# Layer 1 in passes of 5, 6 and 5 result tiles, with the first pass's support work done for two tiles at a time

## The chip, the cores and the metric

The kernel runs on one core of one Trainium2 chip. The metric is the device time of one execution in microseconds. The core has five engines that run side by side and signal one another by semaphores: PE (TensorE, the matrix products), DVE (VectorE), ACT (ScalarE), POOL (GpSimd) and SP (SyncE, which issues most of the transfers). Each engine works through its own list of instructions in order. An instruction with a wait holds back all that stands behind it on its engine.

## The reference

Two layers of a graph network over 2048 nodes with 512 features each, adjacency `adj` of 2048 x 2048. Cut to what matters:

```python
h = max(layernorm(x), 0)
# layer 1
xq = round(min(h / act_alpha, 1) * 15)                    # 4-bit activations
wq = quantised, normalised weight                         # 512 x 512
support = relu(xq @ wq * scale)
q = round(min(support / act_alpha2, 1) * 15)
x = x + (adj @ q) * scale2
# layer 2
h = max(layernorm(x), 0)
A = (adj + adj.T) / 2 + eye ; dinv = rowsum(A) ** -0.5
x = x + adj @ (dinv[:, None] * A * dinv[None, :]) @ h
```

## The kernel before

**Tiles.** x, q and the result are cut into 16 tiles of 128 rows; "tile t" is rows 128t to 128t + 127. Layer 1's large product runs over 16 *steps* (the 128 rows of the transposed adjacency that belong to tile k) and collects result tiles in PSUM banks of 128 x 512. Eight banks don't hold 16 results, so the steps are run three times, in three *passes* (`CHUNKS` 0 to 2), over 6, 5 and 5 result tiles. Layer 2 has two more passes of 8 tiles (`CHUNKS` 3 and 4), and then fourteen blocks of a product by Strassen's scheme (L1508). Result tile t of layer 1 lies in bank t modulo 8.

**A step.** The adjacency is fp32 and is split into a high part (`split_hi`, ScalarE, L606) and a low part (`split_lo`, VectorE, L870); a step of layer 1 (`step`, L1405) is two products a result tile, high and low. `sum_rows` (ScalarE, L614) adds up rows of `adj` for the degrees. Two places for split weights are used in the first pass, three in the second and third (`places`); `weights_used` counts steps that PE has finished and frees a place. SP's loads run four steps ahead, into the ring `stage_t` and `stage_a`.

**The first pass.** While its steps run, the kernel also makes q, tile by tile, one tile's chain being: statistics of x (`stats_x`, VectorE, L803 and L812), the scale and bias (`norm_x`, POOL, four small operations), normalise (`normalise_x`, ScalarE, L559), clip and round (`clip_x`, `round_x`, VectorE, L822 and L830), four transposes (`transpose_x`, PE, L1352) into the bank `turned`, their copy to SBUF (`copy_turned`, L857), four products with the quantised weight (`support_product`, PE, L1363) into the bank `support`, relu (`relu_support`, ScalarE, L575), clip and round (`clip_support`, `round_support`, VectorE, L836 and L842), and then step t can run. PE's list in this pass is written as slots (`slot0`): step s, support product of tile s + 2, transposes of tile s + 3. ScalarE's and VectorE's lists have slots of their own. Part of each is a hardware loop (`Fori`), the rest is written out.

**Between passes.** A result bank is read out by `add_x` (VectorE, L895), which adds the scaled result to x. The first step of a pass waits for the banks that it takes over (`tile_read`). The order of `add_x` and `split_lo` on VectorE at that place is written out by hand.

Of the kernel before, what the change touches and what calls it, by code (L numbers as in the profile page):

```python
# [30 lines left out]
P = 128  # L31
# [7 lines left out]
CHUNKS = [(0, 6), (6, 5), (11, 5), (0, 8), (8, 8)]  # L39
# [14 lines left out]
BANKS = 8  # L54


def quantised_gnn_block(nc, x, adj, adj_t, weight, scalars, x_t, out_t):
# [13 lines left out]
    with ExitStack() as ctx:  # L71
# [60 lines left out]
        turned = bank[:, 6, :].bitcast(BF16)  # L132
        support = bank[:, 7, :]
# [102 lines left out]
        def places(c, k):  # L236


            if c not in (1, 2):
                return w_hi[:, k % 2, :], w_lo[:, k % 2, :]  # L240
            width = CHUNKS[c][1] * P
            at = (0, 2, 1)[(T * (c - 1) + k) % 3] * width
            return tuple(w[:, :, :].rearrange("p b i -> p (b i)")[:, at:at + width] for w in (w_hi, w_lo))
# [308 lines left out]
        def _(act):  # L552
# [9 lines left out]
            def copy_turned(n, j):  # L562
                t = 4 * n + j
                act.wait_ge(turned_ready, t + 1)
                if not isinstance(n, int) or t >= 2:
                    act.wait_ge(support_done, t - 1)
                nc.scalar.activation(xq_t[:, j % 2, :, :].rearrange("p c r -> p (c r)"), turned[:, 0:D],
                                     ACT.Copy).then_inc(xq_t_ready, 1)

            def relu_support(n, j):  # L570
# [4 lines left out]
                nc.scalar.activation(sup[:, j % 2, :], support, ACT.Relu, scale=cst[:, 1:2]).then_inc(sup_ready, 1)  # L575

            def split_hi(c, n, j):
# [8 lines left out]
                if c == 1 and 4 * n + j >= 3:  # L586
                    act.wait_ge(weights_used, T - 1 + 4 * n + j - 2)
                elif c == 1 and j >= 1:
                    act.wait_ge(tile_done, tiles_before[1])
                elif c == 2 and 4 * n + j == 2:  # L590
                    act.wait_ge(tile_done, tiles_before[2])
                elif c == 2:
                    act.wait_ge(weights_used, (T - 1) * 2 + 4 * n + j - (1 if 4 * n + j < 2 else 2))
                elif not isinstance(n, int) or n > 0 or j >= 2:
# [11 lines left out]
                nc.scalar.activation(places(c, 4 * n + j if c in (1, 2) else j)[0][:, :tiles * P],  # L606
# [58 lines left out]
            def slot0(n, j):  # L665
                static = isinstance(n, int)
                s = 4 * n + j if static else None
                split_hi_here = not static or s + 1 < T
                if split_hi_here:
                    split_hi(0, *ahead(n, j, 1))  # L670
                    relu_support(*ahead(n, j, 1))
                if not static or s + 4 < T:
                    normalise_x(*ahead(n, j, 4))
                if split_hi_here:
                    sum_rows(0, *ahead(n, j, 1))


# [31 lines left out]
            with act.Fori(0, 2) as n:  # L709
                for j in range(4):  # L710
                    slot0(*ahead(n, j, 3))
            for s in range(11, T):
                slot0(s // 4, s % 4)
# [86 lines left out]
        def _(dve):  # L800
# [52 lines left out]
            def copy_turned(n, j):  # L853
# [4 lines left out]
                                      turned[:, 0:D]).then_inc(xq_t_ready, 1)  # L858

            def split_lo(c, n, j):  # L860
# [8 lines left out]
                hi, lo = places(c, 4 * n + j if c in (1, 2) else j)  # L869
# [144 lines left out]
            def slot0(n, j):  # L1014
                static = isinstance(n, int)
                s = 4 * n + j if static else None
                if not static or s + 2 < T:
                    copy_turned(*ahead(n, j, 2))
                if not static or s + 3 < T:
                    clip_x(*ahead(n, j, 3))  # L1020
                if not static or s + 1 < T:
                    split_lo(0, *ahead(n, j, 1))
                    clip_support(*ahead(n, j, 1))
                if not static or s + 3 < T:
                    round_x(*ahead(n, j, 3))
                if not static or s + 1 < T:
                    round_support(*ahead(n, j, 1))
                if not static or s + 5 < T:
                    stats_x(*ahead(n, j, 5))

# [26 lines left out]
            with dve.Fori(0, 2) as n:  # L1057
                for j in range(4):
                    slot0(*ahead(n, j, 3))
            for s in range(11, T):  # L1060
                slot0(s // 4, s % 4)

# [8 lines left out]
            add_x(5)  # L1071
# [5 lines left out]
            for k in range(8, T):  # L1077
                split_lo(1, k // 4, k % 4)
                if k % 2:
# [31 lines left out]
            add_x(10)  # L1111
            stats_x1(6, 0)
            split_lo(2, 0, 3)
# [231 lines left out]
        def _(pe):  # L1345
            def transpose_x(n, j):
                t = 4 * n + j
                pe.wait_ge(xq_ready, t + 1)
                if not isinstance(n, int) or t >= 1:
                    pe.wait_ge(xq_t_ready, t)  # L1350
                for i in range(KC):
                    last = nc.tensor.transpose(turned[:, i * P:(i + 1) * P], xq[:, j % 2, i * P:(i + 1) * P], ident[:])  # L1352
                last.then_inc(turned_ready, 1)

            def support_product(n, j, second_half=False):
                t = 4 * n + j
                pe.wait_ge(xq_t_ready, t + 1)
                if not isinstance(n, int) or t >= 1:
                    pe.wait_ge(sup_ready, t)
                for i in range(KC):  # L1360
                    if second_half and i == HALF:
                        pe.wait_ge(wgt_done, 1)
                    last = nc.tensor.matmul(support, xq_t[:, j % 2, i, :], wgt_q[:, i, :], start=(i == 0),  # L1363
# [194 lines left out]
```

## Time and profile before

| | |
|---|---|
| median of 3 runs | 484.27 us (484.16 to 484.41) |
| the profiled execution | 484.05 us, of which the span of its instructions is 482.1 us |
| PE busy | 472.7 us, 98% of the span |
| VectorE busy | 348.7 us, 72% |
| ScalarE busy | 246.8 us, 51% |
| POOL busy | 85.6 us, 18% |
| granted TensorE clock | 1.000 of full speed |

The first pass's steps run from 18.03 to 79.63 us. In rows of the timeline the first number is the start, the second how long the instruction took; matmuls are pipelined, so the distance from one start to the next is what a product costs PE, not its duration. The square brackets at the end of a row give the idle time of the engine ahead of it, and what ended that.

### The profile page before, as it was taken

How to read it: one execution, taken by the hardware profiler on the slowest of the kernel's cores; microseconds unless marked ns; L12 is line 12 of the kernel's file. 1: busy time of each engine (PE TensorE's matmuls, PEld its weight loads, DVE VectorE, ACT ScalarE, POOL GpSimd, SP SyncE). 2: the span in 40 equal slices, each digit the busy share in tenths (PEclk: the TensorE clock that was granted, in tenths of full speed). 3: DMA queues.
4: the chain of work that ended last, by engine and by line, in shares of the span. 5: the costliest groups of instructions: out<-in, count | busy, mean ns of one | idle time of the engine just before them, and what ended most of it. 6: DMA issues, size and time to landing. Idle time of an engine off the chain costs nothing.

```text
span 482.1 us, 6405 instructions
## 1 busy us (share of the span) xinstructions
PE 472.7 (98%) x2117; PEld 378.2 (78%) x2123; DVE 348.7 (72%) x497; ACT 246.8 (51%) x389; POOL 85.6 (18%) x155
## 2 busy tenths in 40 slices
PE   6899999999999999999999999999999999999997
PEld 2466667888888888888888888888888888888886
DVE  6998887557777966665767765439988858857685
ACT  4797787786698555532231231116685333354430
POOL 4545520131520320000000000002500200403400
PEclk9999999999999999999999999999999999999999
DMA  8996568999999455556555666737994796999984
GB/s 284 345 303 257 193 206 255 338 375 243 332 291 329 139 205 182 175 200 206 202 177 181 204 208 196 232 131 199 190 245 127 177 263 238 221 268 215 284 185 162
DMA packets 45832, 110.41 MB, mean 229 GB/s; under 512 B 4208, under 2 KB 6512, under 8 KB 45808
## 3 DMA queue, kind: packets, MB, share of 16 engines
q1 hardware_dynamic: 38992, 97.40, 60.5%
q0 software_dynamic: 6528, 12.58, 14.8%
q8 instruction: 12, 0.20, 0.2%
q10 hardware_dynamic: 288, 0.13, 0.1%
q14 instruction: 12, 0.10, 0.1%
HBM read 105.91 MB, written 4.19 MB: 228 GB/s over the span
## 4 chain that ended last, share of the span: by engine, by line
PE 95%; DVE 2%; DMA 1%; issue 0%; SPq 0%; ACT 0%; DVEq 0%
PE bank L1405 60%; PE bank L1508 31%; PE bank L1363 3%; DMA wgt<-in_weight 1%; PE bank L1352 1%; PE bank L1376 1%; DVE bn L803 1%; SPq L318 0%; DVE x_sb L1334 0%; DVE xq L830 0%; DVE y L822 0%; DVE wgt L999 0%; DVE wst L962 0%; DVE wgt_q L1010 0%; DVE wgt L1007 0%
## 5 line engine op out<-in xcount | busy, mean ns | idle before, releaser
L1405 PE MATMUL bank<-moving,w_hi 128*128 (+1 forms) x762 | 256.6, 391 | 0.1
L1405 PE MATMUL bank<-moving,w_lo 128*128 128x512 f32 (+1 forms) x506 | 197.1, 389 | 0.0
L1405 PEld LDWEIGHTS bank<-moving,w_hi 128*128 128x128 f32 x762 | 143.0, 188 | 30.6 <-issue 0.4
L870 DVE TENSOR_TENSOR w_lo<-stage_t,w_hi 128x640 fp32r<-128x640 f32 (+2 forms) x78 | 78.4, 1005 | 80.2 <-ACT w_hi L606 80.2
L606 ACT ACTIVATE w_hi<-stage_t 128x640 fp32r<-128x640 f32 (+2 forms) x78 | 68.6, 880 | 121.6 <-PE bank L1405 113.9
L1405 PEld LDWEIGHTS bank<-moving,w_lo 128*128 128x128 f32 x506 | 95.0, 188 | 19.4
L1508 PE MATMUL bank<-w_hi,moving 128*128 128x512 f32 x300 | 92.4, 389 | 0.0
L1508 PEld LDWEIGHTS bank<-w_hi,moving 128*128 128x128 f32 x300 | 56.2, 188 | 11.8 <-DVE w_lo L944 0.2
L1508 PE MATMUL bank<-w_lo,moving 128*128 128x512 f32 x150 | 58.4, 389 | 0.0
L1508 PE MATMUL bank<-third_hi,moving 128*128 128x512 f32 x144 | 44.4, 389 | 0.0
L504 POOL DMA_DIRECT2D stage_a<-in_adj_t x8 | 10.7, 1343 | 177.5 <-DMA stage_a<-in_adj_t 153.6
L658 ACT ACTIVATE w_hi<-stage_a 128x1024 fp32r<-128x1024 f32 x20 | 21.2, 1062 | 33.9 <-PE bank L1508 25.1
L614 ACT ACTIVATE stage_a<-stage_a 128x768 f32<-128x768 f32 (+2 forms) x48 | 36.6, 762 | 1.7 <-DMA stage_a<-in_adj 1.7
L944 DVE TENSOR_TENSOR w_lo<-stage_a,w_hi 128x1024 fp32r<-128x1024 f32 x20 | 24.5, 1225 | 17.3 <-ACT w_hi L658 17.3
L885 DVE TENSOR_TENSOR stage_t<-stage_t,stage_a 128x1024 f32<-128x1024 f32 x30 | 36.5, 1218 | 0.0
L1508 PEld LDWEIGHTS bank<-w_lo,moving 128*128 128x128 f32 x150 | 28.2, 188 | 5.8
L1508 PEld LDWEIGHTS bank<-third_hi,moving 128*128 128x128 f32 x144 | 27.0, 188 | 5.6
L658 ACT ACTIVATE w_hi<-stage_t 128x1024 fp32r<-128x1024 f32 x18 | 19.1, 1059 | 20.5 <-PE bank L1508 20.5
L1508 PE MATMUL bank<-third_lo,moving 128*128 128x512 f32 x72 | 28.0, 389 | 0.0
L944 DVE TENSOR_TENSOR w_lo<-stage_t,w_hi 128x1024 fp32r<-128x1024 f32 x18 | 22.0, 1224 | 7.0 <-ACT w_hi L658 6.9
L504 POOL DMA_DIRECT2D stage_t<-in_adj_t x12 | 16.3, 1451 | 49.3 <-DVE third_lo L944 43.2
L658 ACT ACTIVATE third_hi<-stage_t 128x1024 fp32r<-128x1024 f32 x10 | 10.6, 1061 | 14.7 <-PE bank L1508 12.3
(134 smaller groups left out, 456.8 us busy)
## 6 DMA issues: line engine op xcount, KB each, us to landing
stage_t<-in_adj_t SPq DMA_DIRECT2D x38, 512.0 KB, 3.8
stage_a<-in_adj SPq DMA_DIRECT2D x30, 512.0 KB, 4.9
stage_a<-in_adj_t SPq DMA_DIRECT2D x28, 512.0 KB, 5.4
stage_t<-in_adj_t SPq DMA_DIRECT2D x32, 320.0 KB, 5.6
stage_a<-in_adj SPq DMA_DIRECT2D x16, 448.0 KB, 6.3
stage_t<-in_adj_t SPq DMA_DIRECT2D x16, 384.0 KB, 5.2
stage_a<-in_adj SPq DMA_DIRECT2D x16, 384.0 KB, 5.4
stage_t<-in_adj_t POOLq DMA_DIRECT2D x12, 512.0 KB, 11.1
```

The lines of the kernel that those rows point to most:

```text
L504: pool.dma_start(pair_of(block, p).rearrange("p (e i) -> p e i", e=2), quarter(k_half, i_half, c, p), accum_op=ALU.add).then_inc(signal, 16)
L606: nc.scalar.activation(places(c, 4 * n + j if c in (1, 2) else j)[0][:, :tiles * P], from_transpose(c, n, j)[:, :tiles * P], ACT.Copy, **s ...
L614: nc.scalar.activation(stage_a[:, j, :tiles * P], stage_a[:, j, :tiles * P], ACT.Copy, accum_out=parts[:, 3 + c, bass.ds(4 * n + j, 1)]).t ...
L658: nc.scalar.activation(parts_of(PAIRS * u + p)[0], pair_of(UNITS[u][0], p), ACT.Copy).then_inc(block_hi, 1)
L803: nc.vector.bn_stats(bn0[:, j, :], x_sb[:, 4 * n + j, :]).then_inc(bn0_done, 1)
L870: nc.vector.tensor_tensor(lo[:, first:cols], from_transpose(c, n, j)[:, first:cols], hi[:, first:cols].bitcast(F32), ALU.subtract).then_in ...
L885: nc.vector.tensor_tensor(both, both, stage_a[:, j, :], ALU.add).then_inc(sym_added, 1)
L944: nc.vector.tensor_tensor(lo, pair_of(UNITS[u][0], p), hi.bitcast(F32), ALU.subtract).then_inc(block_lo, 1)
L1352: last = nc.tensor.transpose(turned[:, i * P:(i + 1) * P], xq[:, j % 2, i * P:(i + 1) * P], ident[:])
L1363: last = nc.tensor.matmul(support, xq_t[:, j % 2, i, :], wgt_q[:, i, :], start=(i == 0), stop=(i == KC - 1))
L1405: mm = nc.tensor.matmul(bank[:, t % BANKS, :], w[:, i * P:(i + 1) * P], mov, start=(first and m == 0), stop=(last and m == len(passes) - 1))
L1508: mm = nc.tensor.matmul(bank[:, 2 * (u % 4) + m, :], w, mov, start=(k == 0 and i == 0), stop=(k == 7 and i == 2))
```

## The change

The first pass takes 5 result tiles, the second 6. In the first pass the support products, and the transposes, are made for two tiles in a row from step 4 on: PE's list is step k, support products of k + 2 and k + 3, transposes of k + 4 and k + 5, step k + 1. There are two support banks (5 and 7); the two transposed tiles share bank 6 and are copied out in one instruction of 1024 columns. ScalarE's and VectorE's lists of the pass are rearranged by pairs and written out, without loops. The second pass has two places for split weights of 768 columns, the third pass three places in a new sequence (`THIRDS`). The additions at the start of the third pass are those of tiles 5 and 6, then 7 and 8, then 9 and 10, each pair behind one low split; before it was 6 and 7, 8 and 9, 10.

```diff
-CHUNKS = [(0, 6), (6, 5), (11, 5), (0, 8), (8, 8)]
+CHUNKS = [(0, 5), (5, 6), (11, 5), (0, 8), (8, 8)]
+THIRDS = [0, 2, 1] * 4 + [0, 1, 0, 2]
...
-        turned = bank[:, 6, :].bitcast(BF16)
-        support = bank[:, 7, :]
+        turned = [bank[:, 6, :].bitcast(BF16)[:, b * D:(b + 1) * D] for b in range(2)]
+        both_turned = bank[:, 6, :].bitcast(BF16)
+        support = [bank[:, 7, :], bank[:, 5, :]]
...
-            if c not in (1, 2):
+            if c != 2:
                 return w_hi[:, k % 2, :], w_lo[:, k % 2, :]
...
+                if c == 2 and j + 4 * n >= 3:
+                    k = 4 * n + j
+                    act.wait_ge(weights_used, (T - 1) * 2 + max(b for b in range(k) if THIRDS[b] == THIRDS[k]) + 1)
+                elif c != 2 and (not isinstance(n, int) or n > 0 or j >= 2):
                     act.wait_ge(weights_used, (T - 1) * c + 4 * n + j - 1)
                 elif c > 0 and j == 0:
                     act.wait_ge(weights_used, (T - 1) * c)
...
+            for t in range(6, T, 2):
+                split_hi(0, *ahead(0, t, 0))
+                relu_support(*ahead(0, t, 0))
+                relu_support(*ahead(0, t, 1))
+                if t + 4 < T:
+                    normalise_x(*ahead(0, t, 4))
+                sum_rows(0, *ahead(0, t, 0))
+                split_hi(0, *ahead(0, t, 1))
+                if t + 5 < T:
+                    normalise_x(*ahead(0, t, 5))
+                sum_rows(0, *ahead(0, t, 1))
...
+            def copy_two(t):
+                dve.wait_ge(turned_ready, t + 2)
+                dve.wait_ge(support_done, t)
+                nc.vector.tensor_copy(xq_t[:, :, :, :].rearrange("p b c r -> p (b c r)"), both_turned).then_inc(xq_t_ready, 2)
...
+            stats_x(2, 0)
+            quantise_x(1, 3)
+            split_lo(0, 1, 1)
+            quantise_support(1, 1)
+            copy_two(6)
+            stats_x(2, 1)
+            quantise_x(2, 0)
+            stats_x(2, 2)
+            quantise_x(2, 1)
+            stats_x(2, 3)
+            for t in range(6, T, 2):
+                split_lo(0, *ahead(0, t, 0))
+                quantise_support(*ahead(0, t, 0))
+                if t + 2 < T:
+                    copy_two(t + 2)
+                quantise_support(*ahead(0, t, 1))
+                if t + 4 < T:
+                    quantise_x(*ahead(0, t, 4))
+                split_lo(0, *ahead(0, t, 1))
+                if t + 5 < T:
+                    quantise_x(*ahead(0, t, 5))
+                for b in (6, 7):
+                    if t + b < T:
+                        stats_x(*ahead(0, t, b))
...
             split_lo(2, 0, 0)
-            for t in range(6, 8):
+            for t in range(5, 7):
                 add_x(t)
             split_lo(2, 0, 1)
-            for t in range(8, 10):
+            for t in range(7, 9):
                 add_x(t)
             split_lo(2, 0, 2)
+            add_x(9)
             add_x(10)
...
-            with pe.Fori(0, 2) as n:
-                for j in range(4):
-                    slot0(*ahead(n, j, 2))
-            for s in range(10, T):
-                slot0(s // 4, s % 4, last=(s == T - 1))
+            step(0, 2, 0)
+            support_product(1, 0)
+            transpose_x(1, 1)
+            step(0, 3, 1)
+            support_product(1, 1)
+            transpose_x(1, 2)
+            transpose_x(1, 3, second=True)
+            for k in range(4, T, 2):
+                step(0, k, 0)
+                for t in (k + 2, k + 3):
+                    if t < T:
+                        support_product(t // 4, t % 4)
+                for t in (k + 4, k + 5):
+                    if t < T:
+                        transpose_x(t // 4, t % 4, second=(t == k + 5))
+                step(0, k + 1, 1, last=(k + 1 == T - 1))
```

PE's list before, one slot of the first pass, from the last product of a step to the first of the next (the line numbers are those of the kernel before):

```order
L1405 MATMUL bank<-moving,w_lo 128x512
L1363 MATMUL bank<-wgt_q,xq_t 128x512 [waits sup_ready,xq_t_ready]
L1363 MATMUL bank<-wgt_q,xq_t 128x512 x3
L1348 REGISTER_ALU
L1352 MATMUL bank<-ident,xq 128x128 [waits xq_t_ready,xq_ready]
L1352 MATMUL bank<-ident,xq 128x128 x3
L1405 ISA [waits q_ready,lo_ready]
L1405 MATMUL bank<-moving,w_hi 128x512
```

and after, from the end of step 4 to the start of step 5 (here L1421 is the step, L1379 the support product and L1368 the transposes):

```order
L1421 MATMUL bank<-moving,w_lo 128x512
L1379 MATMUL bank<-wgt_q,xq_t 128x512 [waits sup_ready,xq_t_ready]
L1379 MATMUL bank<-wgt_q,xq_t 128x512 x3
L1379 MATMUL bank<-wgt_q,xq_t 128x512 [waits sup_ready,xq_t_ready]
L1379 MATMUL bank<-wgt_q,xq_t 128x512 x3
L1368 MATMUL bank<-ident,xq 128x128 [waits xq_t_ready,xq_ready]
L1368 MATMUL bank<-ident,xq 128x128 x3
L1368 MATMUL bank<-ident,xq 128x128 [waits xq_ready]
L1368 MATMUL bank<-ident,xq 128x128 x3
L1421 MATMUL bank<-moving,w_hi 128x512 [waits q_ready,lo_ready]
```

The transposes that stand here are those of tiles 8 and 9; before, tile 8's stood behind step 5 and tile 9's behind step 6.

VectorE's list before, from the statistics of tile 8 to those of tile 9:

```order
L803 BN_STATS bn0<-x_sb 128x6
...
L812 BN_AGGR mv0<-bn0 128x2 [waits bn0_done]
L857 COPY xq_t<-bank 128x512 [waits support_done,turned_ready]
L821 REGISTER_ALU
L822 TENSOR_SCALAR y0<-y0,cst 128x512 [waits y_ready]
L870 TENSOR_TENSOR w_lo<-stage_t,w_hi 128x768 [waits hi_ready]
L836 TENSOR_SCALAR sup<-sup,cst 128x512 [waits sup_ready]
L830 TENSOR_SCALAR xq<-y0 128x512 [waits y_clipped,turned_ready]
L842 ISA [waits sup_clipped]
L842 TENSOR_SCALAR moving<-sup 128x512
L803 ISA [waits x_loaded1]
L803 BN_STATS bn0<-x_sb 128x6
```

and after, the same stretch and what follows it (here L806 and L815 are the statistics, L825 and L833 clip and round x, L878 the low split, L839 and L845 clip and round the support, L866 the copy of two tiles):

```order
L806 BN_STATS bn0<-x_sb 128x6 [waits x_loaded0]
L815 BN_AGGR mv0<-bn0 128x2 [waits norm0_ready,bn0_done]
L825 TENSOR_SCALAR y0<-y0,cst 128x512 [waits y_ready]
L833 TENSOR_SCALAR xq<-y0 128x512 [waits y_clipped,turned_ready]
L878 TENSOR_TENSOR w_lo<-stage_t,w_hi 128x640 [waits hi_ready]
L839 TENSOR_SCALAR sup<-sup,cst 128x512 [waits sup_ready]
L845 TENSOR_SCALAR moving<-sup 128x512 [waits sup_clipped]
L866 COPY xq_t<-bank 128x1024 [waits support_done,turned_ready]
L806 BN_STATS bn0<-x_sb 128x6 [waits x_loaded1]
L815 BN_AGGR mv0<-bn0 128x2 [waits norm0_ready,bn0_done]
L825 TENSOR_SCALAR y0<-y0,cst 128x512 [waits y_ready]
L833 TENSOR_SCALAR xq<-y0 128x512 [waits y_clipped,turned_ready]
```

Before, the copy between two statistics was that of tile 6 alone, and tile 7 was clipped and rounded around the split and the support of tile 5. After, tile 7 is clipped and rounded in one piece ahead of the split of step 5, and the copy of tiles 6 and 7, which waits for the transposes of both, stands ahead of the statistics of tile 9.

## Rows read from the trace of the kernel before

**Rows 1.** page, busy time by engine, and the chain that ended last

```profile
PE 472.7 (98%) x2117; PEld 378.2 (78%) x2123; DVE 348.7 (72%) x497; ACT 246.8 (51%) x389; POOL 85.6 (18%) x155
...
PE 95%; DVE 2%; DMA 1%; issue 0%; SPq 0%; ACT 0%; DVEq 0%
```

**Rows 2.** timeline, PE, a slot of the first pass: start us, us, engine, line

```profile
33.47 1.04 PE L1363 MATMUL bank<-wgt_q,xq_t 128*128 128x512 bf16 x4
34.34 0.39 PE L1352 MATMUL bank<-ident,xq 128*128 128x128 bf16 x4
34.54 0.47 PE L1405 MATMUL bank<-moving,w_hi 128*128 x1
34.85 0.39 PE L1405 MATMUL bank<-moving,w_lo 128*128 x1
...
37.39 1.04 PE L1363 MATMUL bank<-wgt_q,xq_t 128*128 128x512 bf16 x4
```

**Rows 3.** timeline, PE, the head of its loop in the first pass

```profile
42.18 0.39 PE L1352 MATMUL bank<-ident,xq 128*128 128x128 bf16 x4
42.59 0.49 PE L1405 MATMUL bank<-moving,w_hi 128*128 x1
```

**Rows 4.** timeline, VectorE, a slot of the first pass

```profile
33.44 0.42 DVE L830 TENSOR_SCALAR xq<-y 128x512 bf16<-128x512 f32 x1
...
34.11 0.68 DVE L803 BATCH_NORM_STATS2 bn<-x_sb 128x6 f32 x1
34.94 0.18 DVE L812 BATCH_NORM_AGGREGATE mv<-bn 128x2 f32<-128x6 f32 x1
35.04 0.42 DVE L857 COPY xq_t<-bank 128x512 bf16<-128x512 bf16 x1
35.38 0.48 DVE L822 TENSOR_SCALAR y<-y,cst 128x512 f32<-128x512 f32 x1
35.89 0.96 DVE L870 TENSOR_TENSOR w_lo<-stage_t,w_hi 128x768 fp32r<-128x768 f32 x1
```

**Rows 5.** timeline, VectorE, the end of the first pass

```profile
63.10 0.18 DVE L812 BATCH_NORM_AGGREGATE mv<-bn 128x2 f32<-128x6 f32 x1 [0.15 <-DVE bn L803]
...
71.85 0.48 DVE L836 TENSOR_SCALAR sup<-sup,cst 128x512 f32<-128x512 f32 x1
72.37 0.43 DVE L842 TENSOR_SCALAR moving<-sup 128x512 fp32r<-128x512 f32 x1
```

**Rows 6.** timeline, ScalarE, the same slots of the first pass

```profile
33.39 0.81 ACT L559 ACTIVATE y<-x_sb,bias,rstd 128x512 f32 x1 [0.68 <-POOL bias L459]
...
34.94 0.83 ACT L606 ACTIVATE w_hi<-stage_t 128x768 fp32r<-128x768 f32 x1
...
37.50 0.82 ACT L559 ACTIVATE y<-x_sb,bias,rstd 128x512 f32 x1 [1.07 <-POOL bias L459]
...
65.39 0.81 ACT L559 ACTIVATE y<-x_sb,bias,rstd 128x512 f32<-128x512 f32 x1 [0.50 <-POOL bias L459]
```

**Rows 7.** timeline, all engines, from the first pass to the second

```profile
79.41 0.39 PE L1405 MATMUL bank<-moving,w_lo 128*128 128x512 f32 x1
...
79.89 0.74 ACT L606 ACTIVATE w_hi<-stage_t 128x640 fp32r<-128x640 f32 x1 [0.95 <-PE bank L1405]
...
80.76 0.82 DVE L870 TENSOR_TENSOR w_lo<-stage_t,w_hi 128x640 fp32r<-128x640 f32 x1
...
81.50 1.41 DVE L895 SCALAR_TENSOR_TENSOR x_sb<-bank,cst,x_sb 128x512 f32<-128x512 f32 x2
...
81.90 0.39 PE L1405 MATMUL bank<-moving,w_hi 128*128 128x512 f32 x1
```

**Rows 8.** busy time by engine in two stretches, granted clock, DMA share, GB/s

```profile
38.50:50.00 11.50, 11.34 (x56) 7.97 (x56) 9.99 (x24) 8.45 (x18) 6.40 (x12) 1.00 0.60 219
90.00:114.00 24.00, 24.00 (x107) 19.87 (x107) 12.88 (x21) 18.68 (x43) 5.80 (x16) 1.00 1.01 358
```

**Rows 9.** timeline, PE, the start of the kernel

```profile
2.56 4.46 PE L1416 MATMUL bank<-two_i,ident 128*128 128x512 bf16 x12 [2.56 <-POOL two_i L439]
```

More of the change, by code:

```diff
@@ L574, in relu_support @@
                     act.wait_ge(q_ready, t - 1)
-                nc.scalar.activation(sup[:, j % 2, :], support, ACT.Relu, scale=cst[:, 1:2]).then_inc(sup_ready, 1)
+                nc.scalar.activation(sup[:, j % 2, :], support[j % 2], ACT.Relu, scale=cst[:, 1:2]).then_inc(sup_ready, 1)
             def split_hi(c, n, j):
@@ L708, in _ @@
             sum_rows(0, 0, 3)
-            with act.Fori(0, 2) as n:
-                for j in range(4):
-                    slot0(*ahead(n, j, 3))
-            for s in range(11, T):
-                slot0(s // 4, s % 4)
+            split_hi(0, 1, 0)
+            relu_support(1, 0)
+            normalise_x(1, 3)
+            sum_rows(0, 1, 0)
+            split_hi(0, 1, 1)
+            relu_support(1, 1)
+            normalise_x(2, 0)
+            sum_rows(0, 1, 1)
+            normalise_x(2, 1)
+            for t in range(6, T, 2):
[9 more added lines that the diff above has]
+                sum_rows(0, *ahead(0, t, 1))
             for k in range(T):
@@ L1056, in _ @@
             stats_x(1, 3)
[L1057 to L1061, printed above, removed]
+            copy_turned(1, 1)
+            clip_x(1, 2)
+            split_lo(0, 1, 0)
+            clip_support(1, 0)
+            round_x(1, 2)
+            round_support(1, 0)
+            stats_x(2, 0)
[22 more added lines that the diff above has]
+                        stats_x(*ahead(0, t, b))
             split_lo(1, 0, 0)
@@ L1078, in _ @@
                 split_lo(1, k // 4, k % 4)
-                if k % 2:
+                if k % 2 and k < T - 1:
                     stats_x1(k // 2 - 2, k // 2 % 2)
@@ L1345, in _, with transpose_x @@
         def _(pe):
-            def transpose_x(n, j):
+            def transpose_x(n, j, second=False):
                 t = 4 * n + j
                 pe.wait_ge(xq_ready, t + 1)
-                if not isinstance(n, int) or t >= 1:
+                if t >= 1 and not second:
                     pe.wait_ge(xq_t_ready, t)
                 for i in range(KC):
-                    last = nc.tensor.transpose(turned[:, i * P:(i + 1) * P], xq[:, j % 2, i * P:(i + 1) * P], ident[:])
+                    last = nc.tensor.transpose(turned[j % 2][:, i * P:(i + 1) * P], xq[:, j % 2, i * P:(i + 1) * P], ident[:])
                 last.then_inc(turned_ready, 1)
@@ L1362, in support_product @@
                         pe.wait_ge(wgt_done, 1)
-                    last = nc.tensor.matmul(support, xq_t[:, j % 2, i, :], wgt_q[:, i, :], start=(i == 0),
+                    last = nc.tensor.matmul(support[j % 2], xq_t[:, j % 2, i, :], wgt_q[:, i, :], start=(i == 0),
                                             stop=(i == KC - 1))
@@ L1392, in step @@
                     pe.wait_ge(z_ready, k + 1)
[L1393 removed]
+                hi, lo = places(c, k if c == 2 else parity)
                 if layer == 1:
@@ L1443, in _ @@
             keep_busy(2)
-            def slot0(n, j, last=False):
-                static = isinstance(n, int)
-                s = 4 * n + j if static else None
-                step(0, 4 * n + j, j % 2, last=last)
-                if not static or s + 2 < T:
-                    support_product(*ahead(n, j, 2))
-                if not static or s + 3 < T:
-                    transpose_x(*ahead(n, j, 3))
             support_product(0, 1)
@@ L1475, in _ @@
                     for k in range(1, T):
-                        step(c, k, 0, last=(k == T - 1))
+                        step(c, k, k % 2, last=(k == T - 1))
                     continue
```

58 lines of the change are left out of this document (10 added, 48 removed).

## The prediction

> **What bounds the kernel now.** I read the page's busy shares and its chain first: PE is busy 98% of the span and holds 95% of the chain that ended last [rows 1]. So every wait of PE is paid in full, nothing behind it can win it back, and the question is only what PE does and where it waits. The change touches the layer-1 passes, so next I read PE's timeline in the first pass. A regular slot there is: one support product of four products (33.47 to 34.34, 0.87 us), four transposes (to 34.54, 0.20 us), and a step of twelve products, whose first takes 0.31 us and the other eleven (34.85 to 37.39) 0.231 us each [rows 2]. That is 3.92 us a slot with no gap. Few slots have one; the largest is at the head of PE's loop, 0.41 us instead of 0.20 from the transposes to the step (42.18 to 42.59) [rows 3]. Then I read VectorE in the same stretch: two roundings in 0.67 us (33.44 to 34.11), statistics 0.83 us to their aggregate and 0.10 us more, a copy of four transposes 0.34 us (35.04 to 35.38), the low split of a 768-wide row 0.96 us [rows 4]. The rows of x are late rather than early: tile 6 is rounded by 33.44 + 0.42 = 33.86, and PE turns it at 34.34; that is a lead of only 0.5 us [rows 2, 4].
>
> **The change, part by part.** Sums go against the profiled execution, 484.05 us (span 482.1 us and 1.95 us around it); the median of the runs is 484.27 us, 0.2 us more.
>
> *Products moved.* Sixteen steps lose two products each, and the sixteen steps of the second pass get them: 32 products of 0.231 us leave, 32 of 0.227 us come (79.41 to 81.90 is eleven products) [rows 2, 7]. Gain 0.1 us.
>
> *Fewer changes of kind.* The first step product after transposes costs 0.31 instead of 0.23 us [rows 2]. Before, steps 2 to 14 (13 of them) come after support work; after, steps 2, 3, 4, 5, 7, 9, 11 and 13. Five fewer at 0.08 us: gain 0.4 us.
>
> *Gaps that go.* PE's loop is written out now, so the gap of 0.21 us at its head goes [rows 3]; an estimate for the smaller ones after it is as much again. Gain 0.4 us, bounds 0 and 0.8. Together the gains are 0.9 us, bounds 0.5 and 1.3.
>
> *The second support bank and the wider copy.* The second bank lifts a wait that PE does not show. The copy of 1024 columns is not in the trace: at least the 0.34 us of the 512-wide one, at most two of them, 0.68 us [rows 4]. I take 0.62 us, near the upper end, since twice as many columns pass.
>
> *Transposes ahead of the step.* This is the costly part. Before, the transposes of tile 9 stand behind step 6. After, they stand behind step 4 and ahead of step 5, on an engine that runs in order; so with the transposes of tile 9, steps 5, 6 and all that follows wait for the rounded row of tile 9. I follow the rows in the clock of the old trace.
>
> (a) Tile 6. Steps 0 to 3 are eight products shorter, so PE could be at its transposes at 34.34 - 8 x 0.23 = 32.5. VectorE rounds it only 0.14 us earlier than before, because the split ahead of it is 640 wide (0.82 instead of 0.96 us [rows 4, 7]): 33.7, and 33.8 at PE. Loss 1.3 us, bounds 0.6 and 1.6.
>
> (b) Tile 7, now directly behind, from 34.0. VectorE, after rounding tile 6 at 33.3 to 33.7, rounds a support row (0.34), takes the statistics of tile 8 (0.93), clips tile 7 and rounds it. A clip and a rounding that depends on it take 0.52 + 0.43 us (71.85 to the end at 72.80) [rows 5]: 33.65 + 0.34 + 0.93 + 0.95 = 35.9. Its normalised row was there from 33.39 + 0.81 = 34.2 [rows 6], so it is VectorE's order that holds it. PE goes on at 36.0. Loss 2.0 us, bounds 1.5 and 2.3.
>
> (c) Tile 9. PE: transposes of 7 to 36.2, step 4 with 0.31 + 9 x 0.23 = 2.4, two support products 1.74, transposes of 8 0.2: at the transposes of 9 by 40.5. VectorE, from 35.9: low split of step 5 (0.74; its high half is ready by 34.94 + 0.83 [rows 6]) 36.6, clip and round a support row (0.86) 37.5, the wide copy 38.1. Only then come the statistics of tile 9, whose aggregate starts at 38.95. From there the scale goes through POOL to ScalarE: an aggregate that starts at 34.94 lets ScalarE normalise at 37.50, 2.56 us later; near the end of the pass it was 2.29 us (63.10 to 65.39) [rows 4, 5, 6]. So: normalise 41.5, ready 42.3, clip and round 43.3, PE 43.4. Loss 2.9 us; with the quick POOL row and 0.5 us less on VectorE 2.2, with slow ones 3.4.
>
> (d) The pairs after that. Per pair VectorE has two splits (1.48), four clips and roundings with a dependent wait (4 x 0.90, so 3.6), the wide copy (0.62) and two statistics (1.86): 7.6 us. PE has 20 products (4.6), two support products (1.74), eight transposes (0.4) and one slow first product (0.1): 6.8 us. Where before VectorE lay beside PE with room, it is now the longer one by 0.8 us, in the two pairs that still take statistics (steps 6 and 8). Some of it is absorbed by what VectorE did during (c). I take 1.1 us, bounds 0 and 1.8.
>
> (e) From the second pass to the third. Bank 7 (tile 15) must be read out by the addition of tile 7. Before, that addition stands ahead of the second low split of the pass; now it stands behind it, and that split's high half waits for the whole second pass, since its place lies over the last weights. The same sequence stands in the old trace at the end of the first pass: last product starts at 79.41, ScalarE splits at 79.89, VectorE from 80.76, two additions in the 1.41 us from 81.50, of which the first is over at about 82.25 [rows 7], 82.35 at PE. The ninth product of the next step would start 9 x 0.227 us after 79.41, at 81.45. Loss 0.9 us, bounds 0.5 and 1.0.
>
> (f) Weight places in the second pass: two instead of three. From the end of a step to the next low half ready is 79.41 + 0.23 to 80.76 + 0.82 + 0.1 in [rows 7], 2.04 us, plus 0.1 us for each of the two wider splits: 2.25 us, under the 12 x 0.227 = 2.72 us of a step. Cost nothing while ScalarE and VectorE are free at that time; if the loads lag, rival 3.
>
> Sum: -0.9 + 1.3 + 2.0 + 2.9 + 1.1 + 0.9 = +7.3 us, so 491.35 us; I say 491.3. With all low ends and the largest gains, -1.3 + 0.6 + 1.5 + 2.2 + 0 + 0.5 = +3.5, 487.6 us. With all high ends, -0.5 + 1.6 + 2.3 + 3.4 + 1.8 + 1.0 = +9.6, 493.7 us.
>
> **Rivals.**
> 1. *The rows of x are not what limits the new order.* If tile 9 is rounded by 40.5 and tile 7 by 34.0, PE runs through, (a) to (d) fall away and the gains stay. For it: PE hardly waits in the pass now, and VectorE is busy 10.0 of 11.5 us [rows 8], not all of it. Against: the lead of 0.5 us, and the order of (c), in which tile 9's statistics follow a copy that itself follows the transposes of tile 7. It decides from the point where the chain of (c) is 2.9 us shorter than its rows. Time: 484.05 - 0.9 and up to 0.9 for (e), 483.1 to 484.1 us. Chance 8%, half of it faster by more than 0.2%.
> 2. *POOL and VectorE are quicker when PE stalls.* POOL's part of (c) was 2.29 to 2.56 us with VectorE busy beside it. If it falls to half while VectorE idles, (c) costs 1.6 us and (d) little: 487 to 488.5 us. Chance 15%.
> 3. *Two weight places are too few.* In the second pass the DMA engines are full now (1.01, 358 GB/s [rows 8]). A row sum of ScalarE that waits for its load delays the next split, which with three places cost nothing. Beyond 0.45 us of slack (2.72 - 2.25) each such wait is PE's: 0.2 us in most of 14 steps is 2 to 3 us more, 493.5 us. Against: with six tiles a step moves 832 KB in 2.72 us instead of 768 KB in 2.27 us, which is less per time. Chance 8%.
> 4. *The clock falls in the stalls.* The granted clock is 1.00 in every stretch of the old trace [rows 8], but PE has no gap of 2.9 us there. The twelve filler products at the very start took 4.46 us [rows 9], against 12 x 0.218 = 2.6 at the later rate of the support products: a cold start cost 1.9 us. One fall would give 493.1 us. The Trainium skill ("TensorE: Matmul & The Clock Gate", "Part 1: The HAM clock gate") says that an idle TensorE is gated down to 1.2 GHz and gets 2.4 GHz back after sustained work; no run here shows that after a gap of this length. Chance 7%.
>
> **How the numbers follow.** The sum as worked out has 62%, with its own range of 489.4 to 492.8 us. A measurement of this kernel tells 0.2% (1 us) from no change. Only rival 1 can end at or below that: faster 4%, the same 4%, slower 92%. The range for 8 in 10 takes in rival 2 and part of 3 and 4 and leaves out rival 1: 487.0 to 493.6 us.
>
> **What would show it.** PE's timeline of the new kernel should have a gap of about 2 us ahead of the transposes of tile 7 and one of about 3 us ahead of those of tile 9, both released by VectorE's rounding of x; then gaps of about half a microsecond ahead of steps 8 and 10, released by the rounding of a support row; one of 0.9 us in the first step of the third pass, released by an addition; and no gaps in the second pass. From the end of the second pass on, each stage should take what it took. The prediction is wrong if PE runs through the first pass (rival 1), if the granted clock shows a stretch at the lower level (rival 4), or if the time lies in the second pass (rival 3).

## The result, and the profile after

The changed kernel takes **490.77 us** (median of 4 runs, 490.22 to 491.66); the kernel before took 484.24 us beside it (4 runs, 484.16 to 484.41). The ratio is 1.0138, with a 95% interval of 1.0126 to 1.0150: slower by 6.5 us. The profiled execution took 491.66 us, with a span of 489.9 us; the longest of the four.

The page's busy shares and chain answer to [rows 1]:

```profile
PE 475.4 (97%) x2123; PEld 379.2 (77%) x2123; DVE 349.1 (71%) x492; ACT 247.2 (50%) x389; POOL 80.6 (16%) x155
...
PE 90%; DVE 1%; POOL 0%; issue 0%; ACT 0%; POOLq 0%; DVEq 0%; ACTq 0%
```

PE still bounds the kernel, but its part of the chain fell from 95% to 90%. The waits of PE from 16 to 200 us (line, engine waited for: us in total, times, longest) say where other engines came in:

```profile
PE bank L1368 <- DVE xq L833: 4.8, 4, 2.2
PE bank L1421 <- DVE x_sb L903: 0.7, 1, 0.7
PE bank L1379 <- ACT xq_t L572: 0.4, 2, 0.3
```

Most of it, 4.8 of 5.9 us, is transposes that wait for the rounding of x. PE's timeline from tile 6 on, to be held against the slot of [rows 2]:

```profile
33.71 0.40 PE L1368 MATMUL bank<-ident,xq 128*128 128x128 bf16 x4
35.87 0.40 PE L1368 MATMUL bank<-ident,xq 128*128 128x128 bf16 x4 [1.76 <-DVE xq L833]
...
40.21 0.39 PE L1368 MATMUL bank<-ident,xq 128*128 128x128 bf16 x4
42.79 0.40 PE L1368 MATMUL bank<-ident,xq 128*128 128x128 bf16 x4 [2.19 <-DVE xq L833]
...
43.67 0.63 PE L1421 MATMUL bank<-moving,w_hi 128*128 128x512 f32 x1
44.10 0.63 PE L1421 MATMUL bank<-moving,w_lo 128*128 128x512 f32 x1
...
46.66 0.46 PE L1421 MATMUL bank<-moving,w_lo 128*128 128x512 f32 x1
46.95 0.39 PE L1421 MATMUL bank<-moving,w_hi 128*128 128x512 f32 x1
```

The rows are the transposes of tiles 6, 7, 8 and 9. From 33.71 to 35.87 is 2.16 us, of which four transposes take 0.20: a gap of 1.96 us. From 40.21 to 42.79 the gap is 2.38 us. Then something that no step of the old trace has: products of step 5 that start 0.43 us apart instead of 0.23. The table by stretch (length, busy time of PE, PEld, VectorE, ScalarE, POOL, granted clock, DMA share, GB/s), which answers to [rows 8], says why:

```profile
33.00:43.10 10.10, 6.15 (x39) 3.73 (x38) 8.45 (x20) 6.80 (x14) 5.11 (x13) 1.00 0.82 312
43.10:47.00 3.90, 3.90 (x13) 3.05 (x12) 3.70 (x9) 1.98 (x4) 1.83 (x4) 0.56 0.26 74
47.00:78.00 31.00, 31.00 (x155) 22.30 (x154) 23.62 (x49) 24.79 (x52) 5.74 (x16) 1.00 0.71 218
```

The granted clock fell to its lower level, 1.2 GHz, behind the gap; from 43.67 to 46.66 us it is 0.50. The chain of waits ahead of the gap of tile 9 (start, us, what) is the one that the prediction walked through:

```profile
38.08 0.60 DVE bn L806
...
38.81 0.19 DVE mv L815
...
39.15 0.27 POOL eps L453
...
39.48 0.83 POOL rstd L455
...
40.38 0.19 POOL mean_rstd L461
...
40.65 0.20 POOL bias L464
...
40.87 0.82 ACT y L564
...
41.72 0.50 DVE y L825
...
42.31 0.44 DVE xq L833
...
42.79 0.40 PE bank L1368 x4
```

Statistics on VectorE, four operations on POOL, normalise on ScalarE, clip and round on VectorE, and PE idles through most of it. And at the start of the third pass, against the boundary in [rows 7]:

```profile
124.18 1.40 DVE L903 SCALAR_TENSOR_TENSOR x_sb<-bank,cst,x_sb 128x512 f32<-128x512 f32 x2
...
124.98 0.50 PE L1421 MATMUL bank<-moving,w_hi 128*128 128x512 f32 x1 [0.69 <-DVE x_sb L903]
```

The product that takes over bank 7 starts 1.08 us after the one ahead of it instead of 0.23. In the second pass PE has no wait; its products start at most 0.34 us apart.

One more thing must be known before times of two profiles are set side by side. The first pass does not begin at the same time in every execution: a load of the weight at the very start lands sooner or later. In the changed kernel's profile VectorE waits for it, and the first product of step 0 starts at 18.44 us, against 18.03 in the old kernel's:

```profile
6.06 0.69 DVE L970 BATCH_NORM_STATS2 wst<-wgt 128x6 f32<-128x512 f32 x1 [0.72 <-DMA wgt<-in_weight]
...
18.44 1.51 PE L1392 MATMUL bank<-moving,w_hi 128*128 128x512 f32 x5
```

Over the profiles of all runs that product starts between 17.45 and 19.20 us. So the 0.41 us between these two starts are no more than executions differ by, whatever the change.

### The profile page after: what moved, and what is told of

It is laid out like the page before. It is cut to its first block, busy times and chain, and to the rows that moved or that the text cites. A ratio compares the mean times of both kernels' runs of the same rounds, so it can differ in the third digit from the quotient of the medians.

```text
span 489.9 us, 6298 instructions
## 1 busy us (share of the span) xinstructions
PE 475.4 (97%) x2123; PEld 379.2 (77%) x2123; DVE 349.1 (71%) x492; ACT 247.2 (50%) x389; POOL 80.6 (16%) x155
## 4 chain that ended last, share of the span: by engine, by line
PE 90%; DVE 1%; POOL 0%; issue 0%; ACT 0%; POOLq 0%; DVEq 0%; ACTq 0%
PE bank L1421 57%; PE bank L1525 31%; PE bank L1379 1%; PE bank L1368 0%; DVE x_sb L1350 0%; POOL rstd L455 0%; DVE w_lo L878 0%; ACT y L564 0%; DVE x_sb L903 0%; DVE bn L806 0%; DVE y L825 0%; DVE xq L833 0%; DVE x_sb L1356 0%; DVE x_sb L1352 0%; ACT w_hi L606 0%
## 5 line engine op out<-in xcount | busy, mean ns | idle before, releaser
L1421 PE MATMUL bank<-moving,w_hi 128*128 128x512 f32 (+1 forms) x763 | 258.0, 392 | 0.8 <-DVE x_sb L903 0.7
L1421 PE MATMUL bank<-moving,w_lo 128*128 128x512 f32 (+1 forms) x507 | 198.4, 391 | 0.0
L1421 PEld LDWEIGHTS bank<-moving,w_hi 128*128 128x128 f32 x763 | 143.8, 189 | 32.9 <-DVE w_lo L878 1.5
L878 DVE TENSOR_TENSOR w_lo<-stage_t,w_hi 128x640 fp32r<-128x640 f32 (+2 forms) x78 | 78.2, 1002 | 88.7 <-ACT w_hi L606 88.6
L1421 PEld LDWEIGHTS bank<-moving,w_lo 128*128 128x128 f32 x507 | 95.8, 189 | 19.5
```

Source lines behind the costliest of these rows:

```text
L878: nc.vector.tensor_tensor(lo[:, first:cols], from_transpose(c, n, j)[:, first:cols], hi[:, first:cols].bitcast(F32), ALU.subtract).then_in ...
L1421: mm = nc.tensor.matmul(bank[:, t % BANKS, :], w[:, i * P:(i + 1) * P], mov, start=(first and m == 0), stop=(last and m == len(passes) - 1))
```

## The experiments

Two theories stood at the start. One: VectorE delivers the rows of x and of the support too late, wherever PE's list asks for them. The other, the prediction's: the loss is made by the *place* of the second transposes, ahead of step k + 1 on an engine that runs in order. Later a third came up, a circle through several engines. All intervals below are of the ratio to the kernel before, measured beside each run.

**Products that fill PE's two gaps.** 16 and 20 products of 256 columns on constant data stand where PE would wait for tiles 7 and 9:

```diff
+            def fill_gap(products):
+                for _ in range(products):
+                    nc.tensor.matmul(bank[:, 6, D // 2:], ident[:], filler[:, 0:D // 2], start=True, stop=True)
...
+            fill_gap(16)
             transpose_x(1, 3, second=True)
...
+                    if t == 9:
+                        fill_gap(20)
```

> The changed kernel with 36 filler products of 256 columns (16 ahead of the transposes of tile 7, 20 ahead of those of tile 9), so that PE doesn't stand idle in its two long gaps; they write a free half of the transposes' bank. Changed kernel: 490.77 us, 490.22 to 491.66 over its runs; the run of 490.22 is the one with a granted clock of 1.000 throughout. Theory 'the clock falls because PE was idle, and the slow stretch hides part of VectorE's lag': the granted clock is 1.000, all runs lie within 0.3 us of 490.2, and gaps of about 0.5 us ahead of steps 8 and 10 come up that the profiled run of the changed kernel didn't have. Rival 'the slow stretch is paid in full': 491.66 - 1.85 = 489.8 at the profiled run's place, about 488.9 by the median. Rival 'the fall has nothing to do with the gaps': the same spread of 1.4 us, clock below 1.000 in most runs.

Measured: 490.51 us (490.36 to 490.79), 1.0133 (1.0118 to 1.0149), beside 490.22 to 491.66 without the fillers. The granted clock was 0.999 or 1.000 in all four executions, and now PE waits where the prediction had put its term (d) and the changed kernel's profile showed next to nothing:

```profile
52.41 0.47 PE L1421 MATMUL bank<-moving,w_hi 128*128 128x512 f32 x1 [0.34 <-DVE moving L845]
```

The step starts 0.73 us behind the product ahead of it; step 10 shows 0.74. So each pair costs half a microsecond, and in the changed kernel's profile the stretch at the lower clock had hidden it: while PE was slow, VectorE got ahead. The profiles of the next two experiments and of the one with the early addition, in which the clock did not fall either, show the same two waits. Clock or pairs, PE pays about the same.

**The second transposes moved behind step k + 1.** PE's order is step k, two support products, transposes of k + 4, step k + 1, transposes of k + 5:

```diff
-                for t in (k + 4, k + 5):
-                    if t < T:
-                        transpose_x(t // 4, t % 4, second=(t == k + 5))
+                if k + 4 < T:
+                    transpose_x((k + 4) // 4, (k + 4) % 4)
                 step(0, k + 1, 1, last=(k + 1 == T - 1))
+                if k + 5 < T:
+                    transpose_x((k + 5) // 4, (k + 5) % 4, second=True)
```

> The changed kernel with the second tile's transposes of each pair moved on PE from ahead of step k+1 to behind it, from step 4 on. Theory PE (the loss of 2.4 us ahead of tile 9's transposes comes from where they stand in PE's list): that gap goes, no clock fall, 487.9 to 488.4 us. Theory VectorE (its list and its amount of work set the pace, since step 6's low split and support row stand on it behind the rounding of tile 9): the wait moves to step 6, whose support row is late by 2 us or more, and the time stays within 0.4 us of the changed kernel's undisturbed 490.2 us.

Measured: 490.59 us (490.25 to 493.13), 1.0153 (1.0133 to 1.0174): no gain. The gap ahead of tile 9 is gone, and one of the same size stands at the next step, of 2.6 us from the transposes to it:

```profile
42.20 0.40 PE L1368 MATMUL bank<-ident,xq 128*128 128x128 bf16 x4
44.77 0.47 PE L1421 MATMUL bank<-moving,w_hi 128*128 128x512 f32 x1 [2.18 <-DVE moving L845]
```

The support row of step 6, for which PE now waits, stands on VectorE behind the rounding of tile 9. PE's order does not make the loss; the theory of the place falls. What PE waits for comes at its own time.

**The statistics of tile 9 one low split earlier.** On VectorE they move from behind the copy of two tiles to a place ahead of step 5's low split:

```diff
+            stats_x(2, 1)
             split_lo(0, 1, 1)
             quantise_support(1, 1)
             copy_two(6)
-            stats_x(2, 1)
```

> The changed kernel with the statistics of tile 9 moved on VectorE ahead of the low split of step 5 (from behind the copy of two transposed tiles), so 2 us earlier. Theory VectorE's order: tile 9 is ready about 2 us earlier, the copy and so the support product of tile 6 0.5 us later; the gap ahead of tile 9's transposes falls from 2.4 to about 0.3 us and no clock fall: 488.5 to 489.0 us. Theory POOL/ScalarE (the scale's way through POOL is the long part whenever it starts): gap of 1.5 us or more left, 489.7 or more.

Measured: 489.45 us (489.20 to 489.57), 1.0108 (1.0092 to 1.0123), less gain than the 488.5 to 489.0 us expected. Tile 9's transposes start 1.01 us behind those of tile 8, a gap of 0.8 instead of 2.4 us; part of it came back, as a wait of the support products for the wide copy (0.3 us at 38.85) and as the waits of steps 8 and 10 (half a microsecond each). VectorE's order is a cause, but of about 1 us of the 6.5.

**The division 5, 6, 5 alone**, in the old order of slots, without pairs, second bank or wide copy:

```diff
-CHUNKS = [(0, 6), (6, 5), (11, 5), (0, 8), (8, 8)]
+CHUNKS = [(0, 5), (5, 6), (11, 5), (0, 8), (8, 8)]
```

(with the weight places and additions of the changed kernel).

> The passes of 5, 6 and 5 result tiles alone: weight places and additions of the changed kernel, but the old order by slots on PE, ScalarE and VectorE in the first pass, one support bank, copies of one tile. Theory VectorE: a slot of PE is 3.46 us now, VectorE's work for a tile 3.5 and more, so nearly every slot has small waits for x or support rows, and with the 0.9 us at the third pass the kernel takes 488.0 to 489.6 us: most of the loss comes from the 5-6-5 division, not from the pairs. Theory PE (the transposes ahead of the step are the loss): with the old order the first pass runs through, and only the 0.9 us of the third pass are lost: 484.3 to 485.3 us.

Measured: 489.11 us (488.82 to 489.87), 1.0106 (1.0090 to 1.0121). So about 5 of the 6.5 us belong to the division, and the pairs add 1.1 to 1.7 us to it. PE's own work in a slot of five tiles is 0.87 + 0.20 + 0.31 + 9 x 0.231 = 3.46 us by [rows 2]. The slots are longer: the transposes of two slots in a row start at 48.62 and 52.50, 3.88 us, and over the eight slots from tile 7 to tile 15 (37.09 to 67.65) the mean is 3.82 us.

**An addition ahead of the second low split of the third pass.** Bank 7 is read out as early as before the change:

```diff
             split_lo(2, 0, 0)
-            for t in range(5, 7):
+            for t in range(5, 8):
                 add_x(t)
             split_lo(2, 0, 1)
-            for t in range(7, 9):
-                add_x(t)
+            add_x(8)
```

> The changed kernel with the addition of tile 7 moved ahead of the second low split of the third pass (as it stood in the old kernel). Theory: the wait of 0.85 us in the first step of the third pass goes, and the low split isn't late, as the addition runs while ScalarE makes the high half: 489.9 us against 490.77 (0.85 less than the changed kernel). Rival 'the wait moves on to the second step, whose low split is later by an addition of 0.66 us': gain of 0.2 us at most.

Measured: 490.47 us (489.87 to 490.66), 1.0131 (1.0115 to 1.0146): no gain clear of the spread, where 0.85 us was expected. The wait at the start of the pass is gone, and 20 us later one of the same size has come:

```profile
143.11 0.74 ACT L606 ACTIVATE w_hi<-stage_t 128x640 fp32r<-128x640 f32 x1 [3.08 <-DMA stage_t<-in_adj_t]
...
143.97 0.83 DVE L878 TENSOR_TENSOR w_lo<-stage_t,w_hi 128x640 fp32r<-128x640 f32 x1 [2.55 <-ACT w_hi L606]
...
144.85 0.50 PE L1420 MATMUL bank<-moving,w_hi 128*128 128x512 f32 x1 [0.71 <-DVE w_lo L878]
```

Here ScalarE waits for a load, VectorE for ScalarE and PE for VectorE: 1.10 us from product to product. At the same place of the changed kernel ScalarE idles 2.37 us for the load, and PE's products are 0.38 us apart (145.76 to 146.14). PE comes to it earlier now, and waits 0.72 us longer. That the one wait makes the other is not shown: these are single profiles, and in that of the kernel with the fillers ScalarE waits 1.01 us for this load and PE not at all. The measured times alone show no gain of what the prediction charged for its term (e).

**The statistics of tiles 8 to 15 left out, of the changed kernel and of the one before.** VectorE's and POOL's work for them goes, the scale of earlier tiles is used; the loops of the kernel before are written out for it. Neither version computes the right result.

```diff
             def stats_x(n, j):
+                if n >= 2:
+                    return
```

> The changed kernel without the statistics of tiles 8 to 15 of x (VectorE) and without POOL's four operations for them: these tiles are normalised with the scale and bias of tiles 4 to 7. This takes 8 x 0.93 us off VectorE and the way over POOL off tile 9. Theory VectorE: the gap ahead of tile 7's transposes falls by about 0.9 us, that ahead of tile 9's goes, no clock fall, nothing ahead of steps 8 and 10: 485.8 to 486.6 us. If the transposes' place on PE or a support bank cost anything by itself: 488 us or more.

Measured: 486.44 us (486.20 to 486.64), 1.0050 (1.0036 to 1.0064); some 4 us less than with them. The gap of tile 9 and the waits of the pairs are gone, and tile 7's is 1.4 us. Since both VectorE's work and the way over POOL go, this does not tell the two apart.

> The same left out of the kernel before, with its slot loops written out. Theory VectorE: there the statistics lay beside PE's slots of 3.92 us, so no more than the few small gaps go: 483.5 to 484.1 us.

Measured: 483.20 us (482.76 to 484.29), 0.9983 (0.9974 to 0.9992).

**The kernel before with its slot loops written out** on PE, VectorE and ScalarE:

```diff
-            with pe.Fori(0, 2) as n:
+            for n in range(2):
```

> The kernel before with the loops over slots in the first pass written out on PE, ScalarE and VectorE, nothing else. The term 'gaps that go' of the prediction says 0.4 us less, 483.8 us; if the rows of x set the pace behind the loop head anyway, the gap only moves and the time stays at 484.2 us.

Measured: **483.37 us** (482.65 to 483.60), 0.9986 (0.9977 to 0.9995). Of the versions that compute everything this is the fastest, 0.7 us under the kernel before. In the profiles the eight slots from tile 7's transposes to tile 15's take 31.49 us (37.47 to 68.96) instead of 31.96 (38.26 to 70.22): the gap at the head of PE's loop is a part of that, and slots behind the loop are shorter too. Against it, leaving the statistics out gained 0.17 us in the old order, within the spread, and 4 us in the new one: six tiles covered the statistics' way, five do not. Six just covered it: with the statistics these eight slots have a mean of 3.94 us, without them 3.92 (39.24 to 70.61).

**The circle.** In the division alone I followed the rows of one slot around. On one line each: VectorE's aggregate, POOL's first and last operation, normalise, row sum and split on ScalarE, the low split, the rounding of the support, and the aggregate two slots on:

```profile
45.78 0.18 DVE L810 BATCH_NORM_AGGREGATE mv<-bn 128x2 f32<-128x6 f32 x1 [0.15 <-DVE bn L801]
46.04 0.19 POOL L451 TENSOR_TENSOR eps<-mv,eps_col 128x1 f32<-128x1 f32 x1 [1.64 <-DVE mv L810]
...
47.96 0.32 POOL L462 TENSOR_TENSOR bias<-zero_col,mean_rstd 128x1 f32<-128x1 f32 x1
...
48.49 0.81 ACT L562 ACTIVATE y<-x_sb,bias,rstd 128x512 f32 x1 [1.02 <-POOL bias L462]
...
49.21 0.83 ACT L612 ACTIVATE stage_a<-stage_a 128x768 f32<-128x768 f32 x1
...
50.04 0.72 ACT L604 ACTIVATE w_hi<-stage_t 128x640 fp32r<-128x640 f32 x1
...
50.88 0.83 DVE L868 TENSOR_TENSOR w_lo<-stage_t,w_hi 128x640 fp32r<-128x640 f32 x1 [0.30 <-ACT w_hi L604]
...
52.36 0.42 DVE L840 TENSOR_SCALAR moving<-sup 128x512 f32 x1
...
53.53 0.18 DVE L810 BATCH_NORM_AGGREGATE mv<-bn 128x2 f32<-128x6 f32 x1 [0.15 <-DVE bn L801]
```

From 45.78 to 53.53 is 7.75 us for two slots, 3.87 each. It closes because ScalarE's split stands behind its normalisation, VectorE's statistics behind the split's low half. The old slot, 3.94 us with the loops written out, just covered it. ScalarE and POOL idle in it, as the brackets show, and VectorE is busy for 6.82 of the 7.75 us; it is a latency. To test it, ScalarE's row sum goes into the idle time ahead of the normalisation:

```diff
                     relu_support(*ahead(n, j, 1))
-                if not static or s + 4 < T:
-                    normalise_x(*ahead(n, j, 4))
                 if split_hi_here:
                     sum_rows(0, *ahead(n, j, 1))
+                if not static or s + 4 < T:
+                    normalise_x(*ahead(n, j, 4))
```

> The division 5-6-5 in the old order of slots (489.11 us with nothing else changed), with ScalarE's row sum of a slot moved ahead of its normalisation. In the division alone, a slot of the first pass is 3.86 us, though PE's own work is 3.46 us. Theory of the loop: what sets 3.86 us is a circle over three engines that takes two slots: an aggregate of the statistics (45.78), POOL's four operations (to 48.28), normalise (ScalarE, 48.49), row sum (49.21), split (50.04), low split (VectorE, 50.88), clip, two roundings and the statistics up to the aggregate at 53.53: 7.75 us for two slots. ScalarE idles 0.85 us ahead of each normalisation; with the row sum in that place the circle is some 0.7 us shorter, a slot 3.5 us, and with eight slots in the circle the time falls by 2 to 3 us: 486.4 us, between 485.8 and 487.2. Theory that VectorE simply has too much work for a slot of five tiles: nothing changes, since VectorE's work and order are as they were: 488.8 to 489.4 us.

Measured: 486.26 us (486.08 to 486.50), 1.0044 (1.0031 to 1.0058), 2.85 us below the division alone. The transposes of successive slots:

```profile
51.18 0.39 PE L1351 MATMUL bank<-ident,xq 128*128 128x128 bf16 x4
...
54.66 0.39 PE L1351 MATMUL bank<-ident,xq 128*128 128x128 bf16 x4
...
58.11 0.39 PE L1351 MATMUL bank<-ident,xq 128*128 128x128 bf16 x4
```

Slots of 3.48 and 3.45 us, PE's own length, with VectorE's list untouched; over all eight the mean is 3.53 us (36.88 to 65.14). The circle is what bound the slots of the division, not an excess of VectorE's work. That the same circle closes in the changed kernel with its pairs was not tested by itself.

> The same as the run before it, and the loops over slots are written out besides, as in the run of the old kernel written out, which gained 0.7 us. Theory of the loop: 0.3 to 0.8 us below the run before it, 485.8 us; not below 484.4, since the third pass still starts with the wait of 0.85 us for an addition. Theory that VectorE has too much work: 488.2 to 489.2 us.

Measured: 485.62 us (485.04 to 486.68), 1.0029 (1.0019 to 1.0039). With every slot at PE's own length the division is still 2.25 us behind the old one written out. Its profile shows two places where 1.90 us of that lie. From the first product of step 0 to the transposes of tile 6 it takes 15.30 us (18.42 to 33.72), against 16.10 (17.45 to 33.55) in the old kernel written out: 0.80 us sooner, though PE has eight products (1.85 us) less to do by then. And the wait of 0.85 us at the start of the third pass is there.

## Why the prediction came out as it did, point by point

The direction, the total and the places of the three longest waits came out as forecast. The cause named for the largest of them, the size of (c) and the clock under which (d) was worked out did not, and the errors of the last two went opposite ways; that the median lies only 0.5 us from the forecast is in part luck.

- *Gains, -0.9 us.* Not measured as a sum. Writing the loops out is worth 0.7 us in the kernel before (0.9986); the prediction had 0.4 for it, with bounds up to 0.8. The second pass ran without a wait, as term (f) had it.
- *(a) Tile 6, +1.3.* The transposes start at 33.71 us; 33.8 was forecast. The agreement hides two errors. Counted from the first product of step 0 they come after 15.27 us, against 16.31 before: 1.04 of the 1.85 us of the eight products are won, so 0.8 us were lost here, and the other 0.4 is the later start of this execution. VectorE ends the rounding of tile 6 at 33.66, by this count 0.6 us sooner than before and not 0.14.
- *(b) Tile 7, +2.0.* PE goes on at 35.87 us; 36.0 was forecast.
- *(c) Tile 9, +2.9.* The chain is the forecast one, the size was not: 2.4 us. From the aggregate (38.81) to normalise (40.87) it took 2.06 us, where the prediction took the 2.56 of [rows 4, 6]; it had 2.29 as well, and 2.06 is under both. The copy of 1024 columns took 0.60 us (37.39 to 37.99) of the 0.62 taken.
- *(d) The pairs, +1.1.* Missed in the profile, where step 10 alone waited, 0.16 us. The mechanism is there: wherever the clock stayed up PE waited half a microsecond in each of two pairs, 1.0 us. What failed is the condition under which it was worked out, PE at its full clock.
- *Rival 4, the clock.* Put at 7%, and named there as a sign of being wrong. It happened in the profiled execution: seven products 0.43 us apart from 43.67 to 46.66 and a part-slow one at either edge, 43.31 to 46.95 us in all, 3.64 us for nine products that take 9 x 0.231 = 2.08 at the full clock. That is 1.56 us; the prediction's 1.9 us came from another case, the twelve products of [rows 9], in whose stretch the old trace has a granted clock of 1.00, so that a low clock is not shown there. Since it hid most of term (d), and (c) was smaller, the sum without it and the result with it end close to one another.
- *(e) Second to third pass, +0.9.* 0.85 us in the profile. But as a price it is in doubt: with this wait taken away the time showed no clear gain, and in the one profile a wait for a load of that size stood 20 us later.
- *Rivals 1 to 3.* PE did not run through (1); POOL was quicker by 0.5 us, not by half (2; by the prediction's own terms, with (c) at 1.6 and (d) at nothing, that rival is 489.0 us and not 487 to 488.5); the second pass shows no late weight place (3).

Added up for the profile: -0.9 (the gains as forecast) + 0.4 (the later start) + 0.8 + 1.95 + 2.4 + 0.15 + 1.55 + 0.85 = 7.2 us, and 0.15 us for a small wait at 146.14, of the 7.6 us by which this execution is longer than the old one's (491.66 - 484.05); the last 0.25 us I cannot place. The run with the clock at 1.000 throughout took 490.22 us.

The step that failed in the explanation is the sentence "Transposes ahead of the step. This is the costly part." The second experiment moved them; a wait of the same size then stood ahead of step 6, and the time stayed. What the runs put in its place: at the start of the pass x comes only 0.8 to 1.0 us sooner, where PE has 1.85 us less to do; then a way from statistics over POOL and ScalarE back to VectorE, which six tiles a step just covered and five do not. For the division alone this is shown, at 2.85 us of its 5; for the changed kernel it is argued from the run without statistics. The prediction's rows held this already, since its (c) followed that way once around; it didn't ask whether the way closes on itself from slot to slot.

The change could not have won much in any case. It takes no product away: 32 leave the first pass and 32 come to the second, so its upper end was the forecast 0.9 us of gains. Against that stood 7.4 us of PE work (32 x 0.231), which left a stretch whose latency it had covered and went to one that has no such latency to cover.

## What to carry to other kernels

Work that is moved out of a stretch shortens it only down to the next limit there; look for that limit as a circle, following one row through all engines until it meets the same instruction one or two slots later, and compare that length with the bound engine's slot before the work is moved. Here swapping two instructions of an engine with idle time was worth 2.85 us, while reordering the bound engine's list was worth nothing. When a wait is taken away and the time stays, look for the same size further on: with the fillers and with the later transposes it was simply elsewhere.

## What the runs showed of the hardware

The granted clock can fall behind a short gap, and does so in some executions and not in others. In the changed kernel's profile it was 0.56 over 43.10 to 47.00 us, products at 0.43 instead of 0.23 us, behind PE gaps of 1.96 and 2.38 us. The kernel with the early addition has gaps of the same size (2.0 and 2.4 us, from 33.03 to 35.18 and from 39.52 to 42.13, less 0.20 each) and its profile shows 1.00 in the same stretches. Of the executions of the three kernels with two gaps of some 2 us (the changed one, the one with the later transposes, the one with the early addition), 8 of 13 have a mean clock of 0.997 or less, of those of the other eight changed versions 2 of 53. A mean does not say where the clock fell. One of the two others has a profile, that of the old kernel without statistics, and there it fell ahead of the first pass; the stretch from 10 to 15 us has 0.66:

```profile
10.00:15.00 5.00, 4.31 (x17) 1.43 (x15) 4.81 (x13) 4.46 (x7) 4.61 (x10) 0.66 1.01 320
```

The Trainium skill ("TensorE: Matmul & The Clock Gate", "Part 1: The HAM clock gate") says that an idle TensorE is gated down to 1.2 GHz; on the level the trace agrees, 0.43 us a product being close to twice 0.23. What decides between two executions of one program with the same gaps stays open here.
